# Evictions moved between engines and units re-paced in an adaLN block with attention and eight experts

### What does this kernel compute?

```python
# per core: x is 2048 x 1024 float32, 16 heads of 64, 8 experts
sa, ca, ga, sb, cb, gb = silu(c) @ wmod          # six rows of 1024
ga, gb = sign(ga) * max(|ga|, .25), sign(gb) * max(|gb|, .25)
h = layernorm(x) * (1 + ca) + sa
q, k, v = h @ wq + bq, h @ wk + bk, h @ wv + bv
# q, k, v are reshaped, not transposed, to (B*H, S, D): a "head" is 128
# rows of h, so head g needs row tile g only
ctx = softmax(q @ k.T / 8) @ v
a = layernorm(ctx @ wo + bo + h) * gamma + beta
x = x + ga * a
h = layernorm(x) * (1 + cb) + sb
w = softmax(h @ gate_w + gate_b); w = w * (w >= .1); w = w / sum(w)
x = x + gb * sum_e(w[:, e] * (h @ expert_w[e] + expert_b[e]))
```

### What does the change do?

ScalarE instead of VectorE evicts the K and V units of pairs 1 and 2 and half of pair 3's K (`VALUES`, in heads 1 to 4), each after a fixed exponential. The load of wo is issued after five more loads of modulation rows. The positions of normalizations, sums and the clamping of ga on VectorE move. Head 14 takes G in two pairs of steps instead of five and two whole tiles of expert 0; head 15 takes three tiles as before, but other ones. Biases of two tiles are computed by interleaved matmuls in two row groups; the transpose of the gate weights (W) stands one job ahead of the last tile of expert 1. x joins the sum in expert 5 or 6, and the experts after that go straight to x through a float32 buffer; the last tile is done in two halves.

```diff
-EARLY = (0, 1, 4)
+EARLY = {14: (0, 1), 15: (4, 5, 8)}
...
-        u += [("K", 1, 0), ("K", 1, 1), ("M", 2, 0), ("M", 2, 1), ("K", 1, 2), ("K", 1, 3)]
+        u += [("K", 1, j) for j in range(4)] + [("M", 2, 0), ("M", 2, 1)]
...
-        u += [("G", 0, 0), ("M", 5, 0), ("M", 5, 1)]
-    if h == 15:
-        u += [("E", t, j) for t in EARLY for j in range(2)]
-    if h >= 1:
+        u += [("G", 0, 0), ("M", 5, 0), ("M", 5, 1), ("O", 13, 0), ("O", 13, 1)]
+    if h in EARLY:
+        u += [("E", t, j) for t in EARLY[h] for j in range(2)]
+    if h >= 1 and h != 14:
...
-        "E": (8, 2), "G": (NFC * GATED, 5)}
+        "E": (8, 2), "G": (NFC * GATED, 2)}
...
-SUMS = ([(0, s) for s in (13, 15, 17, 27, 29)] + [(1, s) for s in (1, 2, 3, 6, 8, 24, 26, 28)]
+SUMS = ([(0, s) for s in (13, 15, 17, 27, 29, 31)] + [(1, s) for s in (4, 6, 26, 28, 30)]
...
+JOINS = [5 if t < NT // 2 else 6 for t in range(NT)]
...
-        + [("W", 0, 0)] + [j for t in range(NT) for j in (("B", 2, t), ("E", 2, t))]
+        + [("W", 0, 0), ("E", 1, 15)]
+        + [j for t in range(0, NT, 2) for j in (("B", 2, t), ("B", 2, t + 1), ("E", 2, t), ("E", 2, t + 1))]
...
+VALUES = [u for u in ORDER if u[0] in "KV" and u[1] in (1, 2) or u in (("K", 3, 0), ("K", 3, 1))]
...
-            if k == 19:
+            if k == 24:
                 load_w(q, 3, wo_h)
...
+    def take_values(q, u):
+
+        kind, g, j = u
+        q.wait_ge(sem["unit_done"], UNIT[u] + 1)
+        if kind == "V":
+            q.activation(v4[:, 2 * (g % 2) + j // 2, 8 * (j % 2):8 * (j % 2 + 1), 0:64],
+                         MISC.rearrange("p (g d) -> p g d", g=8), AF.Copy
+                         ).then_inc(sem["unit_free"])
+        else:
+            for i in range(2):
+                fo = 2 * j + i
+                last = q.activation(k4[:, 2 * (g % 2):2 * (g % 2) + 2, fo, :],
+                                    cols(MISC, i, 256).rearrange("p (i t) -> p i t", i=2),
+                                    AF.Identity, bias=bkcol[:, fo:fo + 1])
+            last.then_inc(sem["unit_free"])
...
+            for u in VALUES:
+                if n == 2 * ENDS[UNIT[u]] + 4:
+                    take_values(q, u)
...
+            q.wait_ge(sem["job_free"], k - 2)
             for hh in range(2):
-                mm = q.matmul(cols(out, hh, 512), cols(wT, t // 4, 128)[r:r + NEXP, :],
-                              cols(eb_bf, hh, 512)[r:r + NEXP, :], start=True, stop=True)
-            mm.then_inc(sem["job_done"])
+                for i in range(2):
+                    r = 32 * (t % 4 + i)
+                    mm = q.matmul(cols(P[(k + i) % 4], hh, 512), cols(wT, t // 4, 128)[r:r + NEXP, :],
+                                  cols(eb_bf, hh, 512)[r:r + NEXP, :], start=True, stop=True)
+                    if hh == 1:
+                        mm.then_inc(sem["job_done"])
...
-            if h == 1 and s in (13, 15):
-                clamp_ga(q, s // 15)
+            if h == 1 and s in (19, 22):
+                clamp_ga(q, s // 22)
+            if h == 1 and s in (21, 23):
+                spread_ga(q, s // 23)
...
+        if kind == "E" and e > JOINS[t]:
+            last = k == len(JOBS) - 1
+            for hh in range(2 if last else 1):
+                part = slice(512 * hh, 512 * (hh + 1)) if last else slice(0, DM)
...
+                mult = q.scalar_tensor_tensor(late[:, part], ps[:, part], w, GBb[:, part],
+                                              ALU.mult, ALU.mult)
...
+                add = q.tensor_tensor(XF[t][:, part], XF[t][:, part], late[:, part], ALU.add)
```

More of the change, by code:

```diff
@@ L107, in pace @@
         for u, w in zip(some, wide):
-            if h == 14 and u[0] in "MO":
-                m = max(m, BLOCKS * h + (7 if u[0] == "M" else 10))
             n = SIZE[u[0]][0]
@@ L118 @@
 QUOTA, ENDS = pace()
-SUMS = ([(0, s) for s in (13, 15, 17, 27, 29)] + [(1, s) for s in (1, 2, 3, 6, 8, 24, 26, 28)]
[L122 to L129, removed]
-        + [("W", 0, 0)] + [j for t in range(NT) for j in (("B", 2, t), ("E", 2, t))]
+SUMS = ([(0, s) for s in (13, 15, 17, 27, 29, 31)] + [(1, s) for s in (4, 6, 26, 28, 30)]
+        + [(2, s) for s in (2, 7, 9, 11, 13, 18, 20, 22, 26, 28)] + [(3, s) for s in (7, 9, 13)]
+        + [(4, 17), (4, 24)] + [(h, 24) for h in range(5, 11)])
+JOINS = [5 if t < NT // 2 else 6 for t in range(NT)]
+JOBS = ([("E", 0, 2), ("C", 0, 15), ("E", 0, 3), ("E", 0, 6), ("O", 0, 15), ("G", 0, 12), ("E", 0, 7),
+         ("G", 0, 13), ("E", 0, 9), ("E", 0, 10), ("E", 0, 11), ("G", 0, 14), ("E", 1, 0),
+         ("E", 1, 1), ("E", 1, 2), ("E", 1, 3), ("G", 0, 15)] + [("E", 1, t) for t in range(4, 8)]
+        + [("E", 0, t) for t in range(12, 16)] + [("E", 1, t) for t in range(8, 15)]
+        + [("W", 0, 0), ("E", 1, 15)]
+        + [j for t in range(0, NT, 2) for j in (("B", 2, t), ("B", 2, t + 1), ("E", 2, t), ("E", 2, t + 1))]
         + [("E", e, t) for e in range(3, NEXP) for t in range(NT)])
 JOB = {j: k for k, j in enumerate(JOBS)}
+VALUES = [u for u in ORDER if u[0] in "KV" and u[1] in (1, 2) or u in (("K", 3, 0), ("K", 3, 1))]
 def build_program():
@@ L205, in build_program @@
     identf = nc.alloc_sbuf_tensor_at("identf", [128, 128], F32, offset=at_u32)
+    at_ctx = place[0]
     ctx = [sb("ctx%d" % k, [128, DM], BF16) for k in range(2)]
+    late = nc.alloc_sbuf_tensor_at("late", [128, DM], F32, offset=at_ctx)
     at_pre = place[0]
@@ L320, in sync @@
                         ).then_inc(sem["xf_in%d" % xf_group(t)], 16)
-        for t in range(NT):
+        for t in range(NT - 1):
             q.wait_ge(sem["fin_done"], t + 1)
@@ L324, in sync @@
                         ).then_inc(sem["out"], 16)
-        q.wait_ge(sem["out"], 16 * NT)
+        for hh in range(2):
+            q.wait_ge(sem["fin_done"], NT + hh)
+            q.dma_start(out_h.ap()[128 * (NT - 1):128 * NT, 512 * hh:512 * (hh + 1)],
+                        cols(XF[NT - 1], hh, 512)).then_inc(sem["out"], 16)
+        q.wait_ge(sem["out"], 16 * (NT + 1))
     def mod_rows(k):
@@ L388, in x_and_beta @@
         if t < NT - 1:
-            q.wait_ge(sem["exp_done"], STEPS * (t + 1) + 24)
+            q.wait_ge(sem["exp_done"], STEPS * (t + 1) + 28)
         q.wait_ge(sem["xr_in%d" % (t % 2)], 16 * (t // 2 + 1))
@@ L481, in scalar @@
                 rsqrt(q, 0, 2).then_inc(sem["ln1_rstd"])
-            if h >= 2 and s == 4:
+            if h >= 2 and s == 6:
                 q.wait_ge(sem["ln2_stat"], h - 1)
                 rsqrt(q, 2, 1).then_inc(sem["ln2_rstd"])
-            if h >= 2 and s == (18 if h == 4 else 11 if h < 4 else 13):
+            if h >= 2 and s == (18 if h == 4 else 11 if h < 4 else 15):
                 q.wait_ge(sem["ln3_stat"], h - 1)
                 rsqrt(q, 4 if h == 2 else 3, 1).then_inc(sem["ln3_rstd"])
-            if h // 2 + 2 <= LAST and (h in (1, 3) and s == 15 or h >= 4 and h % 2 == 0 and s == 24):
+            if h // 2 + 2 <= LAST and (h in (1, 3) and s == 13 or h >= 4 and h % 2 == 0 and s == 26):
                 q.wait_ge(sem["ln1_stat"], h // 2 + 3)
                 rsqrt(q, 0, 2).then_inc(sem["ln1_rstd"])
-            if h == 14 and s == 16:
+            if h == 14 and s == 13:
                 gate_exp(q, 0, 0, GATED)
@@ L695, in expert_job @@
                 q.wait_ge(sem["w_in%d" % (e % 4)], expert_at(e))
[L696 to L700, removed]
-            mm.then_inc(sem["job_done"])
-        if kind == "B":
-            r = 32 * (t % 4)
+            last = k == len(JOBS) - 1
+            for hh, fc in ([(hh, fc) for hh in range(2) for fc in range(NFC)] if last
+                           else [(hh, fc) for fc in range(NFC) for hh in range(2)]):
+                mm = q.matmul(cols(out, hh, 512), cols(h2T, NFC * t + fc, 128),
+                              W[e % 4][:, DM * fc + 512 * hh:DM * fc + 512 * (hh + 1)],
+                              start=(fc == 0), stop=(fc == NFC - 1))
+                if fc == NFC - 1 and (last or hh == 1):
+                    mm.then_inc(sem["job_done"])
+        if kind == "B" and t % 2 == 0:
             if t == 0:
@@ L771, in clamp_ga, with spread_ga @@
     def clamp_ga(q, j):
+        sign_and_size(q, MOD[ACC[2]][:, 512 * j:512 * (j + 1)])
+        q.drain()
+        q.scalar_tensor_tensor(cols(u32, 0, 512), cols(u32, 0, 512), 0.5,
+                               cols(u32, 1, 512), ALU.max, ALU.mult)
+    def spread_ga(q, j):
         half = slice(512 * j, 512 * (j + 1))
@@ L775, in clamp_ga @@
             q.wait_ge(sem["gammabeta_in"], 32)
[L776 to L779, removed]
         q.drain()
@@ L790, in evac @@
         ps = bank(u)
-        q.wait_ge(sem["unit_done"], k + 1)
+        if u not in VALUES:
+            q.wait_ge(sem["unit_done"], k + 1)
         if kind == "M":
@@ L813, in evac @@
                           ).then_inc(sem["unit_free"])
-        if kind in "QK":
+        if kind in "QK" and u not in VALUES:
             dst, bias = ((q4, bqcol), (k4, bkcol))["QK".index(kind)]
```

(40 more changed lines are left out.)

### What does the profiler show before the change?

The page is one execution under the profiler, slowest core; times in us unless marked ns, Lnnn a source line. Parts: engine busy times, 40 slices in busy tenths (PEclk is TensorE's granted clock), DMA queues, the critical chain, the costliest instruction groups (busy, mean ns, idle before and its releaser), DMA issues.

```text
span 1115.4 us, 22438 instructions; the slowest of 8 cores (1108.9 to 1115.4 us)
## 1 busy us (share of the span) xinstructions
PE 1028.5 (92%) x9060; PEld 516.8 (46%) x9060; DVE 642.4 (58%) x819; ACT 509.6 (46%) x597; POOL 99.5 (9%) x137
## 2 busy tenths in 40 slices
PE   0788789988999999999998999999999999999997
PEld 0345435545445465554554444443344444444443
DVE  4644677676666776666555657434653333333498
ACT  1037557888889999899999950000000000000000
POOL 1200101201010000000021121011010100000000
PEclk9899899999999999999999999999999999999999
DMA  8999523633242333312176646444004031010033
GB/s 252 194 191 238 164 76 99 180 69 95 77 124 68 104 78 66 98 40 76 50 130 96 112 86 118 147 76 76 1 5 71 10 68 53 24 57 19 1 151 151
DMA packets 83047, 105.62 MB, mean 95 GB/s; under 512 B 51937, under 2 KB 56033, under 8 KB 82946
## 3 DMA queue, kind: packets, MB, share of 16 engines
q0 software_dynamic: 22272, 42.03, 20.1%
q1 hardware_dynamic: 57554, 62.15, 19.6%
q10 hardware_dynamic: 3120, 0.01, 0.2%
HBM read 101.90 MB, written 16.78 MB: 106 GB/s over the span
## 4 chain that ended last, share of the span: by engine, by line
PE 71%; DVE 10%; DMA 8%; DVEq 5%; issue 2%; ACT 2%; POOL 0%; SPq 0%; ACTq 0%; POOLq 0%
PE P L698 34%; PE P L637 10%; PE P L618 8%; PE P L544 7%; PE P L576 4%; DMA wq_sb<-wq 4%; DMA mod<-wmod 4%; PE P L555 3%; DVE facc L1054 2%; ACT PT L477 1%; DVEq L872 1%; DVEq L855 1%; DVEq L863 1%; PE P L587 1%; DVE mod L760 1%
## 5 line engine op out<-in xcount | busy, mean ns | idle before, releaser
L477 ACT ACTIVATE PT<-P 128x1024 bf16<-128x1024 f32 x512 | 491.0, 1024 | 132.2 <-PE P L620 115.3
L1054 DVE SCALAR_TENSOR_TENSOR facc<-P,wgate,facc 128x1024 bf16<-128x1024 f32 x112 | 143.8, 1284 | 199.0 <-PE P L698 197.6
L637 PEld LDWEIGHTS P<-Vt,PT 128*128 128x128 bf16 x4096 | 140.2, 98 | 127.1 <-issue 126.9
L637 PE MATMUL P<-Vt,PT 128*128 128x65 bf16 x4096 | 170.7, 195 | 17.7 <-DVE ct L856 17.1
L698 PE MATMUL P<-wv_sb,h2T 128*128 128x512 bf16 x512 | 113.5, 379 | 0.0
L698 PE MATMUL P<-wk_sb,h2T 128*128 128x512 bf16 x512 | 111.2, 379 | 0.0
L698 PE MATMUL P<-wo_sb,h2T 128*128 128x512 bf16 x512 | 110.8, 379 | 0.0
L698 PE MATMUL P<-wq_sb,h2T 128*128 128x512 bf16 x464 | 101.3, 379 | 0.0
L618 PE MATMUL P<-Qn,Kt 64*128 64x512 bf16 x256 | 82.2, 382 | 7.0 <-ACT PT L477 4.5
L618 PE MATMUL P<-Qx,Kt 64*128 64x512 bf16 x256 | 82.4, 382 | 1.2 <-ACT PT L477 1.0
L620 PE MATMUL P<-Qn,Kt 64*128 64x512 bf16 x256 | 82.5, 383 | 0.0
(11 more groups left out here) (136 smaller groups left out, 857.7 us busy)
## 6 DMA issues: line engine op xcount, KB each, us to landing
mod<-wmod POOLq DMA_DIRECT2D x32, 512.0 KB, 4.8
xin<-x SPq DMA_DIRECT2D x16, 512.0 KB, 4.8
mod<-wmod SPq DMA_DIRECT2D x16, 512.0 KB, 10.3
xr<-x SPq DMA_DIRECT2D x16, 512.0 KB, 4.2
xnew<-xr SPq DMA_DIRECT2D x16, 512.0 KB, 2.6
wq_sb<-ew POOLq DMA_DIRECT2D x16, 256.0 KB, 6.0
wk_sb<-ew POOLq DMA_DIRECT2D x16, 256.0 KB, 7.1
wv_sb<-ew POOLq DMA_DIRECT2D x16, 256.0 KB, 6.2
```

The lines of the kernel that those rows point to most:

```text
L477: q.activation(PT[n % 4][:, :], S[n % 3][:, :], AF.Exp, bias=-3.0, scale=0.125).then_inc(sem["exp_done"])
L637: mm = q.matmul(pv3[:, b, :], cols(PT[n % 4], 4 * i + b, 128), v4[:, h % 4, 2 * p + i, :], start=(p == 0 and i == 0 and b == 0), stop=(p = ...
L1054: q.scalar_tensor_tensor(acc, ps[:, :], w, acc, ALU.mult, ALU.add).then_inc(sem["job_free"])
```

### What were the times without the change?

| what | value |
|---|---|
| time, median of 3 runs (lowest) | 1119.42 us (1118.33) |
| profiled execution: time, span of its slowest core | 1117.0 us, 1115.4 us |
| TensorE / VectorE / ScalarE busy | 1028.5 / 642.4 / 509.6 us |
| one exponential, 128x1024 (512 of them) | 1024 ns |
| a job's eviction, 128x1024 from PSUM (L1054) | 1284 ns |
| last matmul ends / last VectorE operation ends | 1108.8 / 1112.4 us |
| last expert, VectorE per tile: eviction, times gb, plus x | 1.28 + 0.69 + 1.23 us, a tile every 3.46 us |
| TensorE waits before the first bias matmul (L708) | 1.8 us |

### What happened to the run time?

Run time went down by 3.1%.

The changed kernel took 1084.87 us (median of four runs, 1082.94 to 1084.99) against 1119.42 us: a ratio of 0.9692, 95% interval 0.9669 to 0.9715, which is 34.5 us, and 1.1 us below the predicted range. Two further runs of the kernel before (1225.86 and 1270.67 us) fell in a slower state of the chip and are not in the ratio.

What follows compares the result with a forecast made beforehand. The prediction took TensorE to bound the kernel almost everywhere, nearer to ScalarE in head 14. Gains of 7 + 6 + 3.5 + 4 + 1.8 + 2.4, about 25 us, gave 1095 us, 8 times in 10 between 1086 and 1110.

Steps and rivals of the forecast that it cites:

- The stall behind a modulation row: Head 0: VectorE 8.1 us behind a row sharing the DMA with wo, TensorE waiting 6.7 us; 7 us gained.
- ScalarE evicts K and V: Heads 1 to 4: ScalarE has room for eighteen short evictions, so TensorE idles less; 6 us gained.
- The step that failed: Later heads: TensorE idle 1.6 us of 45 taken as the level early windows are measured against; no gain counted there.
- the 25 of the sum: Whole kernel: the predicted gains added together, about 25 us.
- Two more tiles early: Expert 0 tiles moved from job list to head 14: 7 us saved, 3.5 us given back, net 3.5.
- The job list: Expert jobs: gains from overlapped bias matmuls, 4 us, the first bias wait, 1.8 us, and the last expert, 2.4 us.
- Biases: Expert tiles: bias matmuls of two row halves should overlap, 8 pairs; 4 us saved.
- The wait of 1.8 us at the first bias: At the first bias matmul: this TensorE wait goes, 1.8 us gained.
- The end: Last expert: VectorE ends 3.6 us after TensorE; 2.6 us a tile and a halved last one save about 2.4 us.
- The other side: ScalarE holds up exponentials, wo late for head 1: eighteen evictions lose 54 us, 1148 us; slower by over 2%: 0.02.

### Why was the prediction right in direction and too small?

**What made the kernel faster.** No single thing. Of 34.5 us, 14.0 were gained in one head, head 1 (57.4 to 43.4 us), and the largest part of that is the order of two loads: with wo again issued ahead of the modulation rows, head 1 took 52.4 us, 9.0 more. A second source is one step number: GpSimd's addition of beta, moved from step 24 to step 28 of each head, alone took 7.6 us off the kernel before (1109.68 us, ratio 0.9932) and, put back, cost the changed kernel 7.8 us in heads 4 to 13. Both moves together, on the kernel before, brought 16.4 us (ratio 0.9853), about half of the whole. Most of the rest is in the expert jobs, 15.5 us (8.8 before the first bias matmul, 5.0 from there to the last matmul, 1.7 behind it), of which heads 14 and 15 took 5.4 back.

**The stall behind a modulation row: right, 9.0 us instead of 7.** The prediction said that a row shared the DMA with wo. In the kernel before it began in head 0 and ended at 114.2 us, 4.5 us into head 1, so its gain shows in head 1. And the row did not share, it stood behind wo: with wo put back to its early place, at 40.9 us, wo took 72.0 us to land, a row issued at 94 us arrived near 115 us, VectorE stood 8.87 us and a Q unit waited in its queue. The rows landed in a median of 4.5 us once wo came later. The Trainium skill, in "DMA: Bandwidth & Descriptors", section "Two DMAs through the same engine are not ordered", says that descriptors within one queue of one DMA engine start in order. The trace of that run agrees: both loads are issued by GpSimd, wo's packets started from 87.1 to 112.4 us, and those of the rows issued from 94 us on not before 106 us.

**ScalarE evicts K and V: half the 6 us.** The prediction gave 6 us to the evictions in heads 1 to 4. With VectorE evicting everything again those heads rose from 160.5 to 163.6 us, by 3.1. Head 1 kept another 3.0 us that neither wo, sums nor evictions explain; it is left for the new order of units, normalizations and clamping there and was not isolated. Heads 2 and 3 gave 1.4 us back. That heads 1 to 4 without the 9.0 us of wo's place gained 7.1 us, near the 6 counted, is luck: what the evictions fell short came from those 3.0 us in head 1 and, in head 4, from GpSimd's addition (3.1 us when it alone was moved, 1.5 us when it was put back).

**The step that failed: heads 5 to 13 counted as nothing.** The prediction took the TensorE idle time of a later window, 1.6 us of 45, as the level that the kernel would keep ("beyond the later level"). It was no floor: in the same trace TensorE's idle time in the five windows from 315 to 540 us goes from 0.2 to 1.75 us. In the kernel before, heads 5, 7, 9 and 11 took 34.4 us and their neighbours 33.0, because GpSimd's addition ran beside VectorE's scaling of the second tile, which then took 3.00 us instead of 1.28, the context chunk behind it came late, and TensorE waited. After the change the four heads took 33.1, 32.5, 32.8 and 32.6 us, and TensorE was busy for all 45 us from 315 to 360 us. The heads from 5 to 13 gained 8.2 us, most of the 9.5 us by which the gain of 34.5 passed the 25 of the sum. The move is one number in the whole diff, in a line that the shortened diff ahead of the prediction does not show, and TensorE's waits for context chunks stood in the trace (seven from 250 to 560 us, 10.9 us in all, and three of 3.5 us once that number was changed); the two were not brought together. The Trainium skill, in "SBUF — State Buffer", section "SBUF: two separate sides", says that a VectorE operation with two inputs in SBUF and a GpSimd operation that reads SBUF share a port pair, which the one that starts first holds for its whole instruction while the other blocks. The trace agrees: in head 7, with the addition put back to step 24, GpSimd's addition began at 368.80 and ended at 371.30 us, and the scaling that began at 369.39 ended at 372.39 us, 1.09 us after it, near its 1.28 us alone.

**Two more tiles early: 1.6 us net instead of 3.5.** The 7.0 us left the job list as forecast, but heads 14 and 15 grew by 5.4 us, not 3.5. The tiles are the smaller part of that: without them head 14 still took 37.9 us against 34.1 before, and taking them out of the changed kernel made its stretches 5.4 us longer (1091.54 us, ratio to the kernel before 0.9754 instead of 0.9692). With or without the tiles TensorE waits 4.6 us for VectorE in three places of these heads, against 1.5 us in the kernel before: behind gate operations that stand ahead of a context chunk, and behind evictions of modulation rows. So the closer packing of head 14 costs more than the tiles; which of its moves does it was not shown.

**The job list: right.** Biases were put at 4 us and gained 5.0, since four matmuls in two row groups take the 0.60 us of two: a tile with its bias took 4.09 us, a pair of tiles now takes 7.55. The wait of 1.8 us at the first bias went. The end was put at 2.4 us and gained 1.7 (6.6 to 4.9 us after the last matmul).

**The other side.** The fear was that ScalarE, in order, would hold up exponentials for 3 us in each of eighteen evictions, 54 us in all. TensorE's longest wait for such an eviction was 1.7 us, once.

### What carries over to other kernels?

When an idle share looks like a level that every later stage shares, ask the trace what it is made of before using it as a floor; here, heads alternated between 33.0 and 34.4 us, and such a pattern names its cause. Look for one operation whose duration differs between instances (1.28 and 3.00 us) and at what runs on the neighbouring engine in that moment. And issue a large load that is needed late behind the small ones that are needed soon, if they go through the same engine's queue.

### What did the runs show of the hardware?

A VectorE operation of 1.28 us took 3.00 us beside a GpSimd addition of 2.50 us: it waited rather than slowed. Wherever, in these traces, a VectorE operation of that kind and size, with both tensor inputs in SBUF, began while such an addition ran, 0.34 to 1.80 us after its start, it ended 1.08 to 1.10 us after the addition's end, and so took between 1.43 and 3.00 us. VectorE operations with an input in PSUM (context chunks of 0.42 us, evictions of 0.69 us) kept their time beside the same additions. One large collision of this kind is left in the changed kernel, in head 2:

```profile
161.40 2.14 POOL L403 TENSOR_TENSOR xr<-xr,BETGA 128x1024 f32<-128x1024 f32 x1
```

```profile
161.96 2.67 DVE L908 SCALAR_TENSOR_TENSOR u<-pre,mv,GAMGA 128x1024 f32<-128x1024 bf16 x1
```

The next Q unit stands behind it in VectorE's order, so 1.4 us of the wait of 3.3 us for Q that is left in head 2 are of this kind.

The load of wo landed in 71.2 us when it was issued behind other weights in the kernel before, and in 20.1 us when issued later. After that wait of 3.3 us in head 2 of the changed kernel, TensorE took 3.50 us for 16 matmuls of 256 columns, where the 16 before the wait took 1.91 us:

```profile
162.04 1.91 PE L575 MATMUL P<-hT,wq_sb 128*128 128x256 bf16 x16
...
168.38 3.50 PE L575 MATMUL P<-hT,wq_sb 128*128 128x256 bf16 x16 [3.29 <-DVE Qn L858]
```

That is close to half the rate: the granted clock was 1.00 from 160 to 165 us, before the wait, and 0.57 from 168 to 172 us. So the wait cost another 1.6 us behind it.
